# The last graph layer of a four-layer network as one stage, with the work behind each dense sum done block by block

### Which function is being tuned?

```python
def _gcn_conv(x, W, b, src, dst, n):
    h = x @ W
    ...
    norm = dinv[s] * dinv[d]
    msg = norm[:, None] * h[s]
    out = jax.ops.segment_sum(msg, d, num_segments=n)
    return out + b
...
h = jax.nn.relu(_gcn_conv(x, W1, b1, src, dst, n))
z = _gcn_conv(h, W2, b2, src, dst, n)
...
x = _layernorm(x + z, axis=-1)
```

### What was edited?

The first product with weights stays a stage of its own. Everything behind it is a new function, `last_layer`, with one block of engine programs. The two dense sums follow each other on TensorE. While later blocks are summed, VectorE finishes a block of the first sum, TensorE turns it and multiplies it by the second weights, ScalarE applies relu as it copies the turned block, and VectorE scales and splits the product into a second array of parts, four blocks at a time. Loads for the second sum go into the same ring as its buffers come free. In the second sum VectorE applies the scale, bias, residual sum and layer norm two blocks at a time, and the queue stores pairs of blocks. TensorE waits, after each block's sum, for that sum's own end before it frees the buffer of counts. VectorE adds the sums to the block's own row, where the kernel before cleared an array first.

```diff
--- before.py
+++ after.py
@@ -174,10 +174,8 @@
 
         with ExitStack() as ctx:
             g["HP"] = ctx.enter_context(nc.sbuf_tensor("HP", [BN, NB, 3, D], BF16))
-            for c in (1, 2):
-                project(g, f"p3{c}", [(f"L3_gnn_W{c}", None)], tab[128], "gcn", source=X if c == 1 else RES)
-                dense_sum(g, f"e3{c}")
-                gcn_finish(g, f"f3{c}", f"L3_gnn_b{c}", out if c == 2 else None)
+            project(g, "p31", [("L3_gnn_W1", None)], tab[128], "gcn")
+            last_layer(g, out)
...
+def last_layer(g, out):
+
+    nc, a, X, RES, SKIP, HP, planes, eye, cnt1 = (g[k] for k in ("nc", "a", "X", "RES", "SKIP", "HP", "planes", "eye", "cnt1"))
+    RING = NB // 2
+    GRP = 4
+    NGRP = -(-NB // GRP)
+    STORES = (16 * 8, 16 * 6)
...
+            def load(b, k, done):
+
+                sp.wait_ge(S["buffer_free"], done + 1)
+                sp.sem_inc(S["waited"], 1)
+                sp.dma_start(C[:, b % RING].rearrange("p h d -> p (h d)"),
+                             planes[bass.ds(k * NB + b, 1)].rearrange("a l n -> (a l) n")).then_inc(counts_in[b % RING], 16)
+
+            def store(k, i):
+                sp.wait_ge(S["block_ready"], k * (NB // 2) + (i + 1))
+                sp.sem_inc(S["waited"], 1)
+                if 2 * i + 2 < NB:
+                    sp.dma_start(out[2 * i * BN:(2 * i + 2) * BN].rearrange("(b p) f -> p b f", p=BN), z[:, i % 2]).then_inc(stored[i % 2], 16)
+                else:
+                    sp.dma_start(out[2 * i * BN:(2 * i + 1) * BN], z[:, i % 2, 0]).then_inc(stored[i % 2], 16)
+                    sp.dma_start(out[(2 * i + 1) * BN:N], z[0:N - (2 * i + 1) * BN, i % 2, 1]).then_inc(stored[i % 2], 16)
...
+            with sp.Fori(0, n) as k:
+                for b in range(NB):
+                    load(b, k, k * NB + b)
+            with sp.Fori(0, n) as k:
+                for b in range(NB):
+                    load(b, k, n * NB + k * NB + b)
+                    if b % 2 == 1 and b >= RING:
+                        store(k, b // 2 - RING // 2)
+                for i in range((NB - 1) // 2 - RING // 2 + 1, NB // 2):
+                    store(k, i)
+            for u in range(2):
+                sp.wait_ge(stored[u], n * STORES[u] + 16)
...
+            def sums(b, parts, made):
+                for h in range(NB):
+                    mmi = nc.tensor.matmul(ps[0:BN, b % 2, 0:3 * D], C[:, b % RING, h, :],
+                                           parts[:, h].rearrange("p k f -> p (k f)"), start=(h == 0), stop=(h == NB - 1))
+                mmi.then_inc(made, 1)
+
+            def turn(b, k):
+                pe.wait_ge(S["row_ready"], k * NB + (b + 1))
+                pe.wait_ge(S["row_copied"], k * NB + (b + 1))
+                nc.tensor.transpose(psT[:, b % 2, 0:BN], y[:, b % 2, :], eye[0:BN, 0:BN]).then_inc(S["row_turned"], 1)
+
+            def make(b, k):
+                pe.wait_ge(S["row_copied"], k * NB + (b + 3))
+                pe.wait_ge(S["row_taken"], k * NB + (b + 1))
+                nc.tensor.matmul(psY[0:BN, b % 2, 0:D], hT[:, b % 2, :], w2[:], start=True, stop=True).then_inc(S["row_made"], 1)
+
+            pe.sem_inc(S["buffer_free"], RING)
+            pe.sem_inc(S["row_made"], 2)
+            pe.wait_ge(S["consts"], 48)
+            with pe.Fori(0, n) as k:
+                for b in range(NB + 2):
+                    if b < NB:
+                        pe.wait_ge(counts_in[b % RING], k * 32 + (b // RING * 16 + 16))
+                        pe.wait_ge(S["taken"], k * NB + (b + 1))
+                        pe.sem_inc(S["waited"], 1)
+                        sums(b, HP, S["summed"])
+                        pe.wait_ge(S["summed"], k * NB + (b + 1))
+                        pe.sem_inc(S["buffer_free"], 1)
+                    if 1 <= b <= NB:
+                        turn(b - 1, k)
+                    if b >= 2:
+                        make(b - 2, k)
+            with pe.Fori(0, n) as k:
+                for b in range(NB):
+                    pe.wait_ge(counts_in[b % RING], n * 32 + k * 32 + (b // RING * 16 + 16))
+                    pe.wait_ge(S["taken2"], k * NB + (b + 1))
+                    if b == 0:
+                        pe.wait_ge(S["parts_ready"], n * NGRP)
+                    pe.sem_inc(S["waited"], 1)
+                    sums(b, HP2, S["summed2"])
+                    pe.wait_ge(S["summed2"], k * NB + (b + 1))
+                    pe.sem_inc(S["buffer_free"], 1)
+
+        @block.scalar
+        def _(act):
+            n = n_planes(act)
+            act.sem_inc(S["row_copied"], 2)
+            with act.Fori(0, n) as k:
+                for b in range(NB):
+                    act.wait_ge(S["row_turned"], k * NB + (b + 1))
+                    act.wait_ge(S["row_made"], k * NB + (b + 1))
+                    nc.scalar.activation(hT[:, b % 2, :], psT[:, b % 2, 0:BN], ACT.Relu).then_inc(S["row_copied"], 1)
+            with act.Fori(0, n) as k:
+                for i in range(NB // 2):
+                    act.wait_ge(S["var_ready"], k * (NB // 2) + (i + 1))
+                    nc.scalar.activation(var[:, i % 2, :], var[:, i % 2, :], ACT.Sqrt).then_inc(S["rooted"], 1)
+
+        @block.vector
+        def _(dve):
+            V = nc.vector
+            dr = dve.drain
+            n = n_planes(dve)
+
+            def take(b, made, count, taken, acc):
+                dve.wait_ge(made, count)
+                V.tensor_reduce(part[:, b % 2], ps[0:BN, b % 2, 0:3 * D].rearrange("p (k f) -> p f k", k=3), AX.X, ALU.add).then_inc(taken, 1)
+                dr()
+                V.tensor_tensor(acc, acc, part[:, b % 2], ALU.add)
+                dr()
+
+            def row(b, k):
+
+                dve.wait_ge(S["row_made"], k * NB + (b + 3))
+                V.tensor_scalar(RES[:, b, 0:D], psY[0:BN, b % 2, 0:D], cnt1[:, b:b + 1], None, ALU.mult).then_inc(S["row_taken"], 1)
+                if b % GRP == GRP - 1 or b == NB - 1:
+                    b0 = b - b % GRP
+                    m = b + 1 - b0
+                    full, hp, r = RES[:, b0:b + 1, 0:D], HP2[:, b0:b + 1], rest[:, 0:m, :]
+                    dr()
+                    V.tensor_copy(hp[:, :, 0, :], full)
+                    dr()
+                    V.tensor_tensor(r, full, hp[:, :, 0, :], ALU.subtract)
+                    dr()
+                    V.tensor_copy(hp[:, :, 1, :], r)
+                    dr()
+                    V.tensor_tensor(r, r, hp[:, :, 1, :], ALU.subtract)
+                    dr()
+                    V.tensor_copy(hp[:, :, 2, :], r).then_inc(S["parts_ready"], 1)
+
+            def norm_start(i, k):
+                u = i % 2
+                V.tensor_reduce(mean[:, u, :], z[:, u], AX.X, ALU.add)
+                dr()
+                V.tensor_scalar(mean[:, u, :], mean[:, u, :], 1.0 / D, None, ALU.mult)
+                dr()
+                V.tensor_tensor(z[:, u], z[:, u], mean[:, u, :].unsqueeze(2).broadcast_to([BN, 2, D]), ALU.subtract)
+                dr()
+                V.tensor_tensor(sq[:], z[:, u], z[:, u], ALU.mult)
+                dr()
+                V.tensor_reduce(var[:, u, :], sq[:], AX.X, ALU.add)
+                dr()
+                V.tensor_scalar(var[:, u, :], var[:, u, :], 1.0 / D, EPS, ALU.mult, ALU.add).then_inc(S["var_ready"], 1)
+
+            def norm_end(i, k):
+                u = i % 2
+                dve.wait_ge(S["rooted"], k * (NB // 2) + (i + 1))
+                V.reciprocal(var[:, u, :], var[:, u, :])
+                dr()
+                V.tensor_tensor(z[:, u], z[:, u], var[:, u, :].unsqueeze(2).broadcast_to([BN, 2, D]), ALU.mult).then_inc(S["block_ready"], 1)
+
...
+            with dve.Fori(0, n) as k:
+                for b in range(NB + 2):
+                    if b < NB:
+                        take(b, S["summed"], k * NB + (b + 1), S["taken"], SKIP[:, b, :])
+                        if b >= 2:
+                            dve.wait_ge(S["row_turned"], k * NB + (b - 1))
+                        V.scalar_tensor_tensor(out=y[:, b % 2, :], in0=SKIP[:, b, :], scalar=cnt1[:, b:b + 1], in1=bias[:, 0, :],
+                                               op0=ALU.mult, op1=ALU.add).then_inc(S["row_ready"], 1)
+                    if b >= 2:
+                        row(b - 2, k)
+            dr()
+            with dve.Fori(0, n) as k:
+                for b in range(NB):
+                    i = b // 2
+                    take(b, S["summed2"], k * NB + (b + 1), S["taken2"], RES[:, b, 0:D])
+                    if b % 2 == 0:
+                        dve.wait_ge(stored[i % 2], k * STORES[i % 2] + (i // 2 * 16 + 16))
+                    V.scalar_tensor_tensor(out=part[:, b % 2], in0=RES[:, b, 0:D], scalar=cnt1[:, b:b + 1], in1=bias[:, 1, :],
+                                           op0=ALU.mult, op1=ALU.add)
+                    dr()
+                    V.tensor_tensor(z[:, i % 2, b % 2, :], part[:, b % 2], X[:, b, :], ALU.add)
+                    dr()
```

(57 more changed lines are left out.)

### Where does the old version spend its time?

The page is one execution under the profiler, slowest core; times in us unless marked ns, Lnnn a source line. Parts: engine busy times, 40 slices in busy tenths (PEclk is TensorE's granted clock), DMA queues, the critical chain, the costliest instruction groups (busy, mean ns, idle before and its releaser), DMA issues. The chain is left out here.

```text
span 4741.9 us, 55842 instructions
## 1 busy us (share of the span) xinstructions
PE 2848.9 (60%) x18074; PEld 2638.2 (56%) x18075; DVE 2989.2 (63%) x6166; ACT 936.1 (20%) x769; POOL 2723.8 (57%) x2656
## 2 busy tenths in 40 slices
PE   1366665666505566555568246666666657995865
PEld 0355665565504555545458145665666657884744
DVE  6365565556576666666660457777777777996243
ACT  0121122122111222222220021122212213441000
POOL 0577777777607777777770077777777733552000
PEclk9565666666556676777779667777777778996978
DMA  0444444444414454444550255655565534450432
GB/s 20 113 97 105 109 101 98 109 106 97 99 29 111 131 134 134 134 134 131 137 140 20 49 136 149 153 148 147 149 153 148 147 80 104 114 119 2 168 109 74
DMA packets 169180, 526.15 MB, mean 111 GB/s; under 512 B 60576, under 2 KB 87525, under 8 KB 156195
## 3 DMA queue, kind: packets, MB, share of 16 engines
q1 hardware_dynamic: 73757, 299.78, 25.4%
q0 software_dynamic: 95264, 224.28, 18.3%
HBM read 456.40 MB, written 67.48 MB: 110 GB/s over the span
## 5 line engine op out<-in xcount | busy, mean ns | idle before, releaser
L547 POOL DMA_INDIRECT e21G<-table,e21src x858 | 852.7, 994 | 504.5 <-issue 258.9
L547 POOL DMA_INDIRECT e0G<-table,e0src x858 | 852.4, 994 | 435.9 <-issue 401.2
L1344 POOL DMA_INDIRECT t1G<-table,t1idx x806 | 789.1, 979 | 375.8 <-issue 242.9
L1417 PE MATMUL t1psW<-t1CO,t1G 128*128 128x192 f32 x1612 | 426.8, 427 | 314.5 <-issue 301.0
L1417 PEld LDWEIGHTS t1psW<-t1CO,t1G 128*128 128x128 f32 x1612 | 362.7, 254 | 322.0 <-issue 307.1
L571 PE MATMUL e21psQ<-Q,e21OT 121*128 x1716 | 412.4, 409 | 141.0 <-DVE e21G L685 53.1
L571 PEld LDWEIGHTS e21psQ<-Q,e21OT 121*128 121x128 f32 x1716 | 399.8, 326 | 152.8 <-issue 94.2
L564 PE MATMUL e0psQ<-Q,e0OT 121*128 x1716 | 398.7, 371 | 94.2 <-ACT e0OT L602 58.0
L564 PEld LDWEIGHTS e0psQ<-Q,e0OT 121*128 121x128 f32 x1716 | 396.6, 325 | 99.7 <-issue 99.7
L1939 POOL TENSOR_TENSOR e22Z<-e22Z,e22C 121x847 f32<-121x847 f32 (+1 forms) x104 | 200.1, 1956 | 261.0 <-ACT e22Z L1931 261.0
L587 PE MATMUL e21psA<-e21G,e21O 128*121 128x145 f32 x1716 | 275.4, 332 | 106.1 <-DVE e21G L736 106.1
(11 more groups left out here) (428 smaller groups left out, 5336.0 us busy)
## 6 DMA issues: line engine op xcount, KB each, us to landing
e0dstb<-in_dst_p SPq DMA_DIRECT2D x27, 1996.5 KB
e21dstb<-in_dst_p SPq DMA_DIRECT2D x27, 1996.5 KB
e22C<-counts SPq DMA_DIRECT2D x26, 1487.0 KB
Q<-in_type_p SPq DMA_DIRECT2D x62, 416.0 KB
counts<-X SPq DMA_DIRECT2D x13, 1487.0 KB
planes<-SKIP SPq DMA_DIRECT2D x26, 743.5 KB
counts<-RES SPq DMA_DIRECT2D x13, 1487.0 KB
e31C<-planes SPq DMA_DIRECT2D x26, 743.5 KB
```

The costliest lines, as they stand in the source:

```text
L547: nc.gpsimd.indirect_dma_start(out=G[:, u, t, 0:width], out_offset=None, in_=table, in_offset=bass.IndirectOffsetOnAxis(ap=src[:, u, t:t + ...
L1344: nc.gpsimd.indirect_dma_start(out=G[:, q % 2, t, :], out_offset=None, in_=table, in_offset=bass.IndirectOffsetOnAxis(ap=idx[:, q * GT + t ...
L1417: mmi = nc.tensor.matmul(psW[:, k % 2, 0:WIN * NBAS], G[:, q % 2, t, :], CO[:, k % 2, i].rearrange("p w b -> p (w b)"), start=(i == 0), st ...
```

### What were the times without the change?

| | before |
|---|---|
| median time, us | 4744.84 |
| the profiled execution: time, us | 4744.87 |
| its span in the trace, us | 4741.9 |
| TensorE busy, us (share) | 2848.9 (60%) |
| VectorE busy, us (share) | 2989.2 (63%) |
| ScalarE busy, us (share) | 936.1 (20%) |
| GpSimd busy, us (share) | 2723.8 (57%) |

### What happened to the run time?

Faster: a run takes 1.3% less time than it did.

The kernel after took 4686.8 us, the median of four runs (4673.73 to 4691.15), beside 4746.1 us before (4738.65 to 4753.8). The ratio is 0.987 with a 95% interval of 0.9845 to 0.9896: faster by 1.3%, some 59 us, and short of the forecast 80. The time lies 22 us above the forecast 4665 us and above the stated range, which ended at 4683 us.

The account below looks back on a forecast made before the run. TensorE was taken to bound the dense sums, VectorE and barriers the layer between and behind them. From 4745 us, 102 saved in the gaps and 22 added in the sums gave 4665 us, between 4650 and 4683.

Parts of the forecast that it names:

- the two stretches in which TensorE stood between and behind its sums: Last layer: 71.7 us between the dense sums and 51.7 us behind them would shrink, saving 60 and 42 us.
- the price of TensorE's wait for its own last product: Every block of both dense sums: waiting for its own last product leaves a hole of about 0.25 us.
- The gap between the sums: Between the dense sums: one block's chain, 5.5 us, and one block's sum, 4.2 us, partly at lower clock; about 12 us.
- The end: Behind the last block's take: a take, half a dozen operations on two blocks and a small store remain, about 9.5 us.
- TensorE's turn of each block and its product with the second weights: First dense sum: this added TensorE work takes some 0.4 us for a block at the full clock.
- The strongest way to the other side: Both dense sums: holes make the chip grant only 1.2 GHz, doubling 2 x 106 us; 4877 us, slower (chance of slower 0.03).
- That VectorE's new work hides: Beside the dense sums: VectorE's added work, at most some 4.8 us in a block with a split, 2.5 on average, hides.

### Why the prediction had the direction right and the gain 21 us too large

The kernel became faster, 4686.8 us instead of 4746.1, because the two stretches in which TensorE stood between and behind its sums nearly vanished. The marks are the takes, VectorE's reductions of a block's sum. From the last take of the first sum to the first take of the second it went from 71.7 to 14.9 us, and from the last take to the end of the span from 51.7 to 8.4 us. That is 100 us, and the forecast had 102. That the second half pays by itself was shown: with the finish beside the second sum alone, and all else in stages with barriers, the time behind the last take fell from 51.7 to 8.2 us and the kernel took 4722.1 us. The first half was not run alone.

The forecast was 4665 us, between 4650 and 4683, and the time lies above that range. The step that failed is the price of TensorE's wait for its own last product, which the change adds to every block of both sums. The forecast took it from the difference between a product's duration (331 ns) and the pace of products (163 ns). That difference is 0.17 us; the forecast put about 0.25 us a block without saying from what, 12.5 us in all. With that wait taken away, and the end of the sum itself freeing the buffer, the second sum went back from 120.9 to 105.6 us, exactly its length before, and the first from 127.4 to 113.2. The wait cost 29.4 us, that is 0.57 to 0.61 us a block, over twice the estimate; the kernel took 4653.2 us without it.

What the forecast left out is a pause behind the recorded end. The 0.17 us are the overlap of one product with the next, which the wait takes away. On top of them TensorE stands idle for 0.40 us between the recorded end of a block's last product and the next product, and 0.30 us ahead of a turn. In the second sum these pauses are 10.7 us. The result was out before that: VectorE, which waits for the same product, starts its take 0.03 us behind the recorded end, and TensorE's next product comes 0.37 us after that. The Trainium skill, "Perfetto Trace Analysis", section "Tensor Engine Instruction (MATMUL, LD_WEIGHTS)", says that TensorE's end time is an estimate, and that the acknowledgement of the writes and the spread of the semaphore come behind it. In this trace only 0.03 us of the 0.40 can be put down to that, since VectorE had the same semaphore by then, unless it reaches TensorE later than VectorE, which no row shows. What TensorE does in the other 0.37 us was not tested. Behind its wait stand an increment, two waits for others, another increment and the next weights; without the wait it is likely through with these before the sum ends, but no run takes them away one by one.

The other terms, in the order of the forecast:

- The gap between the sums was put at 12 us and measured 14.9. VectorE's chain from the take to the last parts took 7.5 us, not 5.5: a split of four blocks, some 3 us long, was due just ahead of the last one. The first block's sum behind the gap took 7.4 us, at a granted clock of 0.61 in that window, a little more than was allowed for. Loading the second sum's counts ahead is worth 7.4 us of this gap: with these loads issued only behind the splits it was 22.3 us.
- The end was put at 9.5 us and measured 8.4.
- TensorE's turn of each block and its product with the second weights were put at 0.4 us a block; they cost 7.6 us over the first sum, 0.30 a block.
- The start was not in the forecast, which gave no reason for that. From the layer's first load to the first take 58.6 us passed, not 54.7. Three small loads now stand ahead of the counts, which are issued 1.2 us later and let TensorE start 10.1 us behind their issue, not 6.9. With the small loads on another queue the start was as long (58.7 us), since TensorE then waited for a bias; with that wait moved to the first use too, it was 57.3, and the counts still took 9.3. The cause of their delay is open.

The shortfall adds up: 15.0 us in the sums (37.0 for 22), 3.9 at the start, 2.9 in the gap, less 1.1 at the end, is 20.7 us of the last layer's time. The strongest way to the other side, both sums at 1.2 GHz, did not come: they ran at a granted clock of 1.00 and 0.99 despite the holes. That VectorE's new work hides was right: without the own wait it sits beside a second sum of unchanged length, and TensorE was busy for all 95 of 95 us in the first.

### What carries over to other kernels?

When TensorE waits for its own last result only to tell others of it, it pays in every turn of the loop: here 0.57 to 0.61 us a block. Let the result's own semaphore do the telling, and share it among all that need it: that took 29 us off two sums of 248 us together, for a few lines. Price such a wait by a row where the same engine has waited for its own result, or by a run; neither the recorded duration nor the start of another engine that waits for the same result shows it. When small stores are moved beside a stream of large loads, look at what is queued ahead of them: with two output buffers VectorE stopped for 26.4 us when the loads were late, and not at all when they were well ahead. More buffers should cover such a delay too; no run here had them.

### What did the runs show of the hardware that was not expected?

- The same result reached the two engines that waited for it at different times by their rows: VectorE started 0.03 us behind the recorded end of TensorE's last product, TensorE itself 0.40 us behind it.
- A store of 121 KB held VectorE until 31.6 us after its issue where fourteen loads of 743.5 KB had been issued ahead of it over the same queue, and 15.9 us after it over another queue while the loads went on. With the queue changed the kernel spent as long in the second sum all the same, 140.5 us and not 142.3, for the next four stores took 10.1 to 14.1 us each. The kernel after has no such stop: its loads are far ahead when its first store goes (no DMA traffic at all from 4549 to 4557 us). There the last block's store is issued 5.3 us behind the last take, and the span ends 2.7 us after the last issue.
- Loads for the second sum beside the first one did TensorE no harm: without the own wait the DMA share in the first sum was 0.68 (0.45 before), and TensorE was busy for all 95.00 of 95 us at a granted clock of 1.00.
